# Two of the last layer's eight expert scores spread over the partitions by matrix products, and parts of the schedule moved by a step

## The edit

Experts 0 and 1 of the last layer get their scores spread over the partitions by TensorE into PSUM (four products of a broadcast column with the identity for each); VectorE reads them there, and three pairs of scores instead of four go through DRAM. The first half's blocks start one step later against the ranking, the routing and the first layer's MLP. The pieces behind them (picks, sums, second mixer, last experts) also move by one step, the second half's blocks do not. The picks of the third and the fourth sequence, before both at step 70, stand at 69 and 71.

```diff
@@ -129,10 +129,13 @@


 ACT_NORMS = "p"
+
+SPREAD = 2
+SCORE_PAIRS = (EXPERTS - SPREAD) // 2
 LATER_AT = FIRST_PAIR + N_SEQ * PAIRS + 2
 NORM_AT, FF_AT = [-3, 8, 16, 24], [3, 12, 21, 30]
-ROUTE0_AT, RANK_AT, BLOCKS_AT, PICK_AT, COMB0_AT = [15, 24, 33, 42], [28, 46], [38, 54], [53, 54, 70, 70], [55, 57, 71, 73]
-MIXER1_AT, EXPERTS1_AT = [58, 62, 78, 82], [71, 83, 92, 101]
+ROUTE0_AT, RANK_AT, BLOCKS_AT, PICK_AT, COMB0_AT = [15, 24, 33, 42], [28, 46], [39, 54], [54, 55, 69, 71], [56, 58, 72, 74]
+MIXER1_AT, EXPERTS1_AT = [59, 63, 79, 83], [72, 84, 93, 102]


 def numbers(order, *kinds):
@@ -459,6 +462,13 @@
                 for i, (lhsT, rhs) in enumerate(pairs):
                     ins = e.matmul(psum[:, cols], lhsT, rhs, start=(i == 0), stop=(i == len(pairs) - 1))
                 return ins
+
+            def spread_scores(g, ex):
+                psum, sig = take_bank(e, ("spread", g, ex))
+                for t in range(TILES):
+                    ins = e.matmul(psum[:, t * P:(t + 1) * P], route[g][:, t, 1, ex:ex + 1].to_broadcast([P, P]),
+                                   ident, start=True, stop=True)
+                ins.then_inc(sig, 1)

             for piece in ORDER:
                 kind, g = piece[0], piece[-1]
@@ -739,9 +749,16 @@
                     ins.then_inc(sig, 1)
                 elif kind == "expert1":
                     _, g, ex = piece
+
+                    for near in (0, 1) if ex == 0 else (ex + 1,):
+                        if near < SPREAD:
+                            spread_scores(g, near)
                     if ex > 0:
                         n = g * EXPERTS + ex - 1
-                        e.wait_ge(scaled_done, n + 1)
+                        if ex - 1 < SPREAD:
+                            wait_read(e, "spread", g, ex - 1)
+                        else:
+                            e.wait_ge(scaled_done, g * (EXPERTS - SPREAD) + ex - SPREAD)
                         for name, w in (("e1", w_e1), ("e3", w_e3)):
                             if n == 0:
                                 e.wait_ge(load[name], 16)
@@ -806,7 +823,7 @@
                             for i in range(2):
                                 e.wait_ge(sorted_out[2 + i], 16 * len(range(i, BLOCK_PAIRS, 2)))
                         if g >= 2:
-                            e.wait_ge(scaled_done, EXPERTS * (g - 1))
+                            e.wait_ge(scaled_done, (EXPERTS - SPREAD) * (g - 1))
                     elif LATER_TURN[piece] < 2:
                         wait_written(e, *end_of_hT(("turn0", LATER_TURN[piece] + N_SEQ - 2)))
                     elif LATER_TURN[piece] == 2:
@@ -1358,9 +1375,15 @@
                         n = g * EXPERTS + ex
                         if n >= 3:
                             wait_written(e, "e3", (n - 3) // EXPERTS, (n - 3) % EXPERTS)
-                        e.wait_ge(scores_in[n // 2 % 3], 16 * (n // 6 + 1))
-                        e.tensor_tensor(scaled[n % 3], hT_of("p", g), score_pairs[n // 2 % 3][:, n % 2, :].unsqueeze(1)
-                                        .to_broadcast([P, KD, SEQ]), ALU.mult).then_inc(scaled_done, 1)
+                        if ex < SPREAD:
+                            psum, free = wait_written(e, "spread", g, ex)
+                            e.tensor_tensor(scaled[n % 3], hT_of("p", g), psum[:, :].unsqueeze(1)
+                                            .to_broadcast([P, KD, SEQ]), ALU.mult).then_inc(free, 1)
+                        else:
+                            q = g * SCORE_PAIRS + (ex - SPREAD) // 2
+                            e.wait_ge(scores_in[q % 3], 16 * (q // 3 + 1))
+                            e.tensor_tensor(scaled[n % 3], hT_of("p", g), score_pairs[q % 3][:, ex % 2, :].unsqueeze(1)
+                                            .to_broadcast([P, KD, SEQ]), ALU.mult).then_inc(scaled_done, 1)
                     if ex > 0:
                         n = g * EXPERTS + ex - 1
                         if ex == 1 and g < 2:
@@ -1563,7 +1586,7 @@
                         e.dma_start(expert_rows[a][blocks[0] * P:(blocks[-1] + 1) * P, :]
                                     .rearrange("(b p) d -> p b d", p=P), y_sorted[(i - 3) % 2][:, 0:len(blocks), :]
                                     ).then_inc(sorted_out[2 * a + (i - 3) % 2], 16)
-                elif kind == "rows1" or kind == "expert1" and piece[2] in (0, 2):
+                elif kind == "rows1" or kind == "expert1" and piece[2] == 0:
                     g = piece[1]
                     if kind == "rows1":
                         wait_read(e, "rows1", g)
@@ -1571,11 +1594,12 @@
                         e.wait_ge(scores_out, 16 * (g + 1))
                         if g == 0:
                             e.wait_ge(scattered[1], 16 * 2 * HT)
-                    for pair in range(2) if kind == "rows1" else (2 + piece[2] // 2,):
-                        q = g * EXPERTS // 2 + pair
+                    for pair in range(2) if kind == "rows1" else (2,):
+                        q = g * SCORE_PAIRS + pair
+                        first = SPREAD + 2 * pair
                         if q >= 3:
                             e.wait_ge(scaled_done, 2 * (q - 2))
-                        e.dma_start(score_pairs[q % 3], score_dram[g, 2 * pair:2 * pair + 2, :].partition_broadcast(P)
+                        e.dma_start(score_pairs[q % 3], score_dram[g, first:first + 2, :].partition_broadcast(P)
                                     ).then_inc(scores_in[q % 3], 16)
                 elif piece == ("gated", 2):
                     e.wait_ge(gated_done, 3 * KD)
```

## What the kernel has to compute

```python
# second layer: 2 of 8 experts per token
top_vals, top_idx = jax.lax.top_k(x_flat @ w_router, 2)
probs = jax.nn.softmax(top_vals, axis=-1)
w_tok = zeros((N, E)).at[rows, top_idx].add(probs)
h = jnp.square(jax.nn.relu(einsum('nc,ecd->ned', x_flat, w_fc)))
out = einsum('nec,ne->nc', einsum('ned,edc->nec', h, w_proj), w_tok)
...
# last layer: the token is scaled by its score ahead of the expert
scores = jax.nn.sigmoid((xt @ gate.T).astype(jnp.float32))
_, sel = jax.lax.top_k(scores + expert_bias[None, :], TOP_K)
top_scores = jnp.take_along_axis(scores, sel, axis=1)
...
xb = (routed * scores_sorted[:, None]).astype(jnp.bfloat16)
for e in range(NUM_EXPERTS):
    h = jax.nn.silu(xb @ w1e.T) * (xb @ w3e.T)
    oe = (h @ w2e.T)
    out_r = out_r + jnp.where((expert_ids == e)[:, None], oe, 0.0)
out = silu(xt @ shared_w1.T) * (xt @ shared_w3.T) @ shared_w2.T
out = out.at[token_idx].add(out_r)
```

## Where the time went without the edit

| | |
|---|---|
| time, median of 3 runs | 1127.83 us (1127.24 to 1129.49) |
| the profiled execution, its own time | 1129.22 us |
| its span in the profile | 1127.4 us |
| busy: TensorE / VectorE / ScalarE / GpSimd | 85% / 64% / 43% / 30% |
| busy from 560 to 600 us: TensorE / VectorE | 40.00 / 13.96 of 40 us |
| busy from 1000 to 1040 us: TensorE / VectorE | 17.86 / 31.26 of 40 us |
| chain that ended last: TensorE / VectorE / GpSimd / DMA | 53% / 18% / 8% / 4% of the span |

### Profiler output for the unedited kernel

How to read it: one execution, slowest core, us unless ns; L and a number is a source line. 1 busy time by engine, 2 the same in 40 slices (tenths; PEclk the granted TensorE clock), 3 DMA queues, 4 the chain that set the end, 5 groups by cost and what they waited for, 6 DMA issues and landing times.

```text
span 1127.4 us, 20749 instructions
## 1 busy us (share of the span) xinstructions
PE 954.8 (85%) x8005; PEld 594.7 (53%) x8012; DVE 717.2 (64%) x1456; ACT 489.8 (43%) x884; POOL 335.4 (30%) x385
## 2 busy tenths in 40 slices
PE   4898999899989999969999999967984657946674
PEld 3455555555555556546666658856653423524242
DVE  2598789768986898931324434325568666787636
ACT  2554644365436544521232223423775236773222
POOL 2718054524463345510001231362002511001101
PEclk9999999899999999989999999978998668977877
DMA  8201034502311224121000025553110120020221
GB/s 310 82 30 49 6 94 134 172 6 57 83 26 29 54 59 125 53 96 69 0 1 1 24 79 155 167 173 104 38 38 23 57 75 1 21 73 1 94 74 39
DMA packets 57919, 78.15 MB, mean 69 GB/s; under 512 B 17344, under 2 KB 41408, under 8 KB 57184
## 3 DMA queue, kind: packets, MB, share of 16 engines
q1 hardware_dynamic: 54128, 66.84, 18.9%
q0 software_dynamic: 3504, 9.97, 3.2%
q10 hardware_dynamic: 192, 0.03, 0.0%
HBM read 57.60 MB, written 18.68 MB: 68 GB/s over the span
## 4 chain that ended last, share of the span: by engine, by line
PE 53%; DVE 18%; POOL 8%; issue 8%; ACT 6%; DMA 4%; SPq 3%; DVEq 0%; POOLq 0%; ACTq 0%
PE bank L460 32%; PE bank L684 4%; PE dots_mem L627 4%; DVE area L1052 3%; POOL sorted_rows L1467 2%; PE dots_mem L542 2%; PE bank L548 2%; PE bank L476 2%; PE bank L560 2%; PE dots_mem L460 2%; POOL w_in L1481 2%; DVE stats L1061 2%; DVE rowB L1052 2%; DVE quad_mem L1362 1%; DVE area L1330 1%
## 5 line engine op out<-in xcount | busy, mean ns | idle before, releaser
L460 PE MATMUL bank<-hT,w_in 128*128 128x512 f32 x576 | 266.2, 607 | 13.1 <-DVE rowB L1052 9.0
L1052 DVE SCALAR_TENSOR_TENSOR area<-bank,params,area 128x511 f32<-128x511 f32 (+2 forms) x213 | 157.9, 742 | 41.2 <-ACT area L779 40.1
L460 PEld LDWEIGHTS bank<-hT,w_in 128*128 128x128 f32 x576 | 105.8, 193 | 127.5 <-issue 108.6
L1052 DVE SCALAR_TENSOR_TENSOR rowB<-bank,params,rowB 128x511 f32<-128x511 f32 (+2 forms) x192 | 142.2, 741 | 39.9 <-ACT rowB L779 39.6
L1404 POOL TENSOR_SCALAR stats<-stats 128x4 f32<-128x4 f32 (+1 forms) x37 | 9.2, 247 | 465.1 <-DVE stats L1065 426.2
L1420 POOL TENSOR_TENSOR area<-area,consts 128x512 f32<-128x512 f32 x64 | 82.9, 1296 | 183.4 <-DMA area<-cum_rows 183.3
L684 PE MATMUL bank<-w_in,quad_mem 128*128 x368 | 94.2, 398 | 4.1 <-issue 3.7
L779 ACT ACTIVATE rowB<-bank,params 128x512 f32<-128x512 f32 x64 | 49.7, 777 | 104.8 <-PE bank L460 104.8
L460 PE MATMUL bank<-quad_mem,XN 128*128 128x512 bf16 x121 | 41.4, 478 | 53.4 <-DVE quad_mem L1362 52.9
L779 ACT ACTIVATE area<-bank,params 128x512 f32<-128x512 f32 x71 | 55.1, 776 | 66.6 <-PE bank L460 66.3
L1200 DVE TENSOR_TENSOR area<-bank,area 128x512 f32<-128x512 f32 x32 | 22.1, 691 | 93.9 <-PE bank L460 88.8
(11 more groups left out here) (217 smaller groups left out, 1721.1 us busy)
## 6 DMA issues: line engine op xcount, KB each, us to landing
area<-cum_rows SPq DMA_DIRECT2D x128, 128.0 KB, 3.1
sorted_rows<-quad_mem SPq DMA_DIRECT2D x2, 2944.0 KB, 15.7
quad_mem<-sorted_rows SPq DMA_DIRECT2D x22, 256.0 KB, 3.4
expert_rows<-quad_mem SPq DMA_DIRECT2D x22, 256.0 KB, 2.2
w_in<-in_w_in SPq DMA_DIRECT2D x9, 512.0 KB, 7.3
y_mem<-score_rows SPq DMA_DIRECT2D x6, 512.0 KB, 4.1
wide<-score_rows SPq DMA_DIRECT2D x5, 512.0 KB, 5.1
w_in<-score_rows SPq DMA_DIRECT2D x5, 512.0 KB, 4.8
```

What stands on the lines that cost most here:

```text
L460: ins = e.matmul(psum[:, cols], lhsT, rhs, start=(i == 0), stop=(i == len(pairs) - 1))
L1052: ins = e.scalar_tensor_tensor(out=dst[:, s:SEQ], in0=banks[b][:, 0:SEQ - s], scalar=w(TAPS - 1 - s), in1=dst[:, s:SEQ], op0=ALU.mult, op1 ...
```

## Expected

No engine is full from 800 us on; a chain of in-order waits between VectorE, GpSimd, TensorE and DMA bounds the kernel. Gains 11 + 3.5 + 2 + 1 = 17.5 us give 1110; less a 1.5 us loss, 1112 us, range 1104 to 1121.

## Timing with the edit

New time over old: 0.9868, so faster.

The changed kernel takes 1113.26 us (median of 4, 1112.44 to 1114.47) against 1128.20 us of the kernel before (median of 4 beside it, 1127.24 to 1129.49). The ratio is 0.9868, with a 95% interval of 0.9851 to 0.9885: about 15 us less. The profiled execution took 1113.52 us, its span is 1111.7 us.

What follows compares the result with a forecast made beforehand.

Steps and rivals of the forecast that it cites:

- eight gathers moved ahead would fit into GpSimd's idle time: GpSimd, idle 64.65 us before the sixteen gathers: the third sequence's eight fit there, since the second half's blocks end around 850.
- The 11 us predicted for moving the gathers ahead: GpSimd, ahead of the statistics for the first sequence's last experts: the chain loses about 11 us.
- VectorE's scans allow no more than these 11 us: VectorE, scans running until about 876 us: they limit the gain from moving gathers to about 11 us.
- The 3.5 us from spreading the scores by products in the first sequence: First sequence's last experts: expert 0 starts some 5 us earlier, expert 2 still needs the DMA, leaving about 3.5 us.
- the predicted 0.60 us: TensorE: four products of the spread's shape cost 0.60 us, so two spreads are cheap.
- 1 us each predicted for the spread: Third and fourth sequence's last experts: 1 us gained in each; in the last only 1.50 us of idle time remain.
- Starting the first half's blocks a step later: Second half's ranking and scatter begin a little earlier: about 1 us gained.
- The 1.5 us taken off: Second sequence: spread banks held until VectorE comes block TensorE's ring, a loss of 1.5 us.

## Review

### Why the prediction was right, and which sizes were off

Predicted were 1112 us, from 1104 to 1121; measured were 1113.26 (1112.44 to 1114.47), 15 us under the kernel before. The mechanism held: gathers moved out of the chain's way on GpSimd gave most of the gain. That the sum came so close is in part luck: the spread was booked too high, the step shift too low, a loss was taken off that did not come, and these made up for one another.

**The main cause is the place of eight gathers in GpSimd's order, together with the step that gives them room.** Before, sixteen gathers stood between two sets of statistics for which the first sequence waited, 23.82 us from one to the other; after, eight stand there, and it is 13.27 us. With the third and fourth sequence's gathers put together again and everything else kept, the kernel took 1122.93 us (ratio to the kernel before 0.9941, where the full change has 0.9868). With those gathers split and the steps moved, and all scores still read through DRAM, it took 1116.12 us (0.9894): most of the 15 us. What the spread adds to that, 0.0026 of the ratio or 3 us, lies within the intervals of the two. The two parts need each other: from the scatter of the first half's tokens to the transposes of the first sequence's scores, the traces have 269.55 us before, 263.03 with the split alone, 266.19 with the moved steps alone and 255.60 with both, so the two together give 14.0 us, where one by one they add up to 9.9.

**That eight gathers moved ahead would fit into GpSimd's idle time was right only with the moved steps, and the prediction did not say so.** Moved two steps forward in the old schedule, the eight gathers began at 857.74 us and pushed the statistics of the first sequence's second mixer back from 864.78 to 869.00; that kernel took 1122.28 us (ratio 0.9967, 0.9934 to 1.0000). In the changed schedule the second half's last block products begin on TensorE at 838.24 instead of 849.74, the gathers at 843.32, and 9.35 us of idle time are left behind them. The moved steps do this by the order: before, 7 us of the second mixer's input products (L460) stand ahead of the last block products (L684); after, they (L463) stand behind them (L694).

Before:

```profile
842.88 7.03 PE L460 MATMUL bank<-hT,y_mem 128*128 128x512 f32 x16
849.74 1.03 PE L684 MATMUL bank<-w_in,quad_mem 128*128 x4
```

After:

```profile
838.24 1.12 PE L694 MATMUL bank<-w_in,quad_mem 128*128 x4 [1.77 <-ACT quad_mem L990]
...
840.92 7.03 PE L463 MATMUL bank<-hT,y_mem 128*128 128x512 f32 x16
```

The reading from the trace of before, blocks done around 850 and statistics at 865, left 15 us for gathers that need 11 and for the blocks' way out to DRAM; that was too tight to call it room.

**The 11 us predicted for moving the gathers ahead were right in sum, but by luck: two amounts that were not in the prediction cancelled.** GpSimd's part was 10.55 us. Of it 3.21 us went again: TensorE's order has the second sequence's output products, which end at 884 us, ahead of the first sequence's turn (the transposes that open its last layer), so the statistics came 11.9 us earlier in the timeline and the turn only 8.7. Then 3.26 us came back, because TensorE went from those products into the turn without idle time. Before it had idled for 7.21 us and did the next products, on TensorE's timeline, at the lower of its two clock levels, 1.2 instead of 2.4 GHz (the granted clock from 892.5 to 904.5 us was 0.51 of full speed):

```profile
892.51 1.97 PE L476 MATMUL bank<-consts,normed 128*128 128x128 f32 x8 [7.21 <-ACT normed L936]
895.17 3.58 PE L460 MATMUL bank<-w_gate,w_in 128*128 128x8 f32 x16 [0.69 <-ACT w_in L818]
898.60 6.49 PE L460 MATMUL bank<-w_in,XN 128*128 128x512 f32 x8
```

The same three took 1.04, 1.95 and 3.68 us after, at a granted clock of 1.00 (883.8 to 891.2 us); of what this saved, 1.81 us went into a new wait for VectorE's routing. The eight traces agree: from the turn to the transposes of the scores it is 9.14 to 9.16 us in the four kernels with the split, and 12.37 to 12.44 in the four without it. Over the wider stretch from 880 to 920 us the granted clock (the third number from the end) rose from 0.70 to 0.87 of full speed. In the kernel before:

```profile
880.00:920.00 40.00, 22.27 (x71) 13.59 (x70) 24.88 (x82) 13.75 (x26) 12.88 (x17) 0.70 0.25 79
```

And in the changed kernel:

```profile
880.00:920.00 40.00, 29.13 (x114) 16.74 (x114) 31.49 (x92) 17.17 (x33) 5.80 (x8) 0.87 0.11 40
```

The Trainium skill has this behaviour in "TensorE: Matmul & The Clock Gate", Part 1: a gate passes half of the clock pulses to an array that has been idle, and all of them to one that has been busy. The two times of the turn here, 1.97 us after 7.21 us of idle time and 1.04 us without any, agree.

**That VectorE's scans allow no more than these 11 us was right.** With the fourth sequence's eight gathers moved forward too, GpSimd waited 10.39 us for VectorE's statistics instead, and the kernel took 1114.75 us (ratio 0.9883, with the changed kernel's inside its interval): no further gain is seen.

**The 3.5 us from spreading the scores by products in the first sequence was too much; it was 1 to 1.5 us.** The prediction took TensorE's 8.03 us of idle time ahead of expert 0 for a wait on the DMA alone. But VectorE, which multiplies the tokens by the scores, was itself at work on statistics and sums that stand ahead in its order, and waited only 0.89 us for the DMA in the kernel before, where it began at 911.87 us. In the kernel with nothing but the spread it began at 910.91; that kernel took 1125.83 us, not told apart from the kernel before (ratio 0.9985, 0.9962 to 1.0008). In the changed kernel TensorE's idle time is still 4.75 us, now for VectorE, and from the transposes of the scores to expert 0's product it is 7.13 us instead of 8.63. The price of a spread was too low as well: the predicted 0.60 us was that of four transposes to 8 rows, whereas the eight full products of two spreads took 1.95 us.

**The third and fourth sequence: 1 us each predicted for the spread, a little less measured.** From the transposes of the scores to expert 0's product it is 8.45 us before and 7.67 after in the third, 8.14 and 7.66 in the fourth: 0.8 and 0.5 us. The prediction's reading was right that the output products of the sequence before had hidden most of the DMA.

**Starting the first half's blocks a step later: 1 us predicted, 3 measured.** From the first half's scatter to the second mixer's statistics the kernel with nothing but the moved steps takes 226.36 us against 229.40; it took 1125.31 us, ratio 0.9961 (0.9941 to 0.9981). The second half's ranking stands one block step earlier in TensorE's and VectorE's order, and its scatter begins 4.00 us earlier against the first half's; about 1 us of it is given back further on.

**The 1.5 us taken off because spread banks in PSUM, held until VectorE comes, would block TensorE did not come.** In the second sequence the spread's banks wait for VectorE from about 974 us on, but TensorE's next wait for VectorE was 7.69 us (7.70 before), and from the transposes of the scores to expert 0's product it is 28.46 us against 28.47.

### What to carry to other kernels

Where an engine works a fixed list in order, look at what stands between two links of the chain, and ask not only whether the engine has idle time before but whether the data of the moved work is there when that idle time begins: eight gathers moved into 65 us of idle time gained 6.5 us in the trace (0.33% of the time by the runs, with zero at the edge of the interval), and 14 us together with the moved steps, by which the blocks that feed them were done 11 us earlier. A wait in which a DMA shows may hide another engine's work behind it, as TensorE's 8.03 us did, of which VectorE waited for the DMA only 0.89: read that engine's own timeline through the wait before booking it as a gain, and do the same for the engine that would be next in line. A gain at one link is paid out only as far as the next engine's order allows, and may be returned by TensorE's clock where an idle stretch goes.

### What the runs showed of the hardware that was not expected

The same instructions take up to about twice as long by the clock that TensorE has at that moment (the eight transposes of a turn 1.97 or 1.04 us), and a stage with the same products differs by several us between kernels. From the fourth sequence's turn (the transposes that open its last layer) to the transposes of its scores, TensorE took 13.39 us in the kernel before and 13.69 in the changed one, but 10.04 in the kernel with the gathers split and the steps moved, without the spread, and 9.30 in that with nothing but the spread, though this stretch runs the same products in all four; the granted clock over it was 0.58, 0.57, 0.78 and 0.84 of full speed. Among the executions of the kernel with nothing but the split, the shortest span, 1115.1 us, went with a mean granted clock of 0.935 and spans of 1126.1 and 1126.0 us with 0.922, though not in strict order (1117.3 us with 0.929, 1120.8 with 0.932); that the clock makes the scatter is not shown, only that they go together. A difference of 3 us between two single traces is therefore no evidence for a change until it is found, event by event, in the stage where the kernels differ.
